# Three one-head PSUM banks each for maxima and scores, and another order of the first transfers

## What was changed

The maxima get a third bank, and the scores go from two pairs of banks to three single banks (six banks in all, as before). Each score matmul raises the semaphore, and one exponential over 512 columns follows each. In the lead-in, the values of item 0 are projected right behind its queries, at steps 29 and 30 of item -2 (they were at steps 9 and 10 of item -1); the context of item 1 is loaded ahead of the first query stack, and behind the first key stack as before; and of the first two stacks every second transfer is issued by ScalarE's queue, the others by SyncE's. The key stack's buffer is still taken over once the last score of the item two before is done, counted in units of 64.

```diff
--- before.py
+++ after.py
@@ -128,7 +128,8 @@
                 (22, "y", 0), (24, "y", 1), (25, "raw", 1), (29, "negmax", 0), (31, "raw", 2)],
 }
 
-FIRST = [(2, "k", 0), (3, "k", 1), (14, "xnT", 0), (18, "xnT", 1), (24, "q", 0), (26, "q", 1)]
+FIRST = [(2, "k", 0), (3, "k", 1), (14, "xnT", 0), (18, "xnT", 1), (24, "q", 0), (26, "q", 1), (29, "v", 0),
+         (30, "v", 1)]
 FIRST_K_AT = 4
 
 NORM_AT = {"cross": 6, "mixture": 0}
@@ -158,6 +159,7 @@
     q_part, k_part = part_terms()
     ROWS = HD * len(q_part)
     LEAD = 12
+    BANKS = 3
     x_sb, ident, identb, own_rows = G["x"], G["ident"], G["identb"], G["own"]
     with Phase(nc, name) as ph:
         shapes = {"wk": [P, C, D], "wq": [P, C, D], "bqk": [P, 2, C], "wv": [P, C, D], "bv": [P, D], "bo": [P, D],
@@ -213,8 +215,8 @@
         gpart = ph.sb("gpart", [P, TILES], F32)
         ffo = ph.sb("ffo", [P, 2, D], F32)
 
-        ps_max = ph.ps("ps_max", [P, 2, S], F32)
-        ps_sc = ph.ps("ps_sc", [P, 4, S], F32)
+        ps_max = ph.ps("ps_max", [P, BANKS, S], F32)
+        ps_sc = ph.ps("ps_sc", [P, BANKS, S], F32)
         ps_out = ph.ps("ps_out", [P, S], F32)
         ps_t = ph.ps("ps_t", [P, S], F32)
 
@@ -256,7 +258,7 @@
                 return [(Item(0), w, c) for m, w, c in FIRST if m == n]
             near = [q.plus(k) for k in (-1, 0, 1, 2)]
             return [(x, w, c) for x in near if x.there for m, w, c in TURNS[x.kind]
-                    if m == n and q.number + shift(w, c) == x.number]
+                    if m == n and q.number + shift(w, c) == x.number and (x.later or w != "v")]
 
         def occupant(q, n):
 
@@ -280,6 +282,12 @@
                     i = copy(stack[ROWS:ROWS + 8, 4 * g:4 * g + 4, kt * P:(kt + 1) * P], own_rows[ROWS:ROWS + 8])
             return i
 
+        def stack_rows(engine, q, here, part_of, stack, r):
+
+            engine.dma_start(stack[q.parity][HD * r:HD * r + HD, :, :],
+                             scratch[here, part_of[r]].rearrange("c (h d) s -> d (c h) s", d=HD)
+                             ).then_inc(stack_in, 16)
+
         @block.sync
         def _(sp):
             def context(q):
@@ -295,10 +303,9 @@
 
             def stacked(q, here, part_of, stack):
 
-                for r, part in enumerate(part_of):
-                    sp.dma_start(stack[q.parity][HD * r:HD * r + HD, :, :],
-                                 scratch[here, part].rearrange("c (h d) s -> d (c h) s", d=HD)
-                                 ).then_inc(stack_in, 16)
+                for r in range(len(part_of)):
+                    if q.later or r % 2 == 0:
+                        stack_rows(sp, q, here, part_of, stack, r)
 
             def parts_to_scratch(here, parts, done):
                 sp.dma_start(scratch[here].rearrange("t c p s -> p (t c) s"),
@@ -311,22 +318,19 @@
                     parts_to_scratch(1, qparts, q_out)
                     sp.wait_ge(k_out, nxt.count(16, 16))
                     if nxt.number >= 2:
-                        sp.wait_ge(score_ps, nxt.plus(-2).count(STEPS, STEPS))
+                        sp.wait_ge(score_ps, nxt.plus(-2).count(64, 64))
                     stacked(nxt, 0, k_part, kstack)
-                if q.number == -1:
-                    sp.wait_ge(q_out, nxt.count(16, 16))
-                    stacked(nxt, 1, q_part, qstack)
                 if ahead.there and ahead.cross and ahead.later:
                     if nxt.cross:
                         sp.wait_ge(taken["v"], nxt.count(2, 2))
                     context(ahead)
+                if nxt.there:
+                    sp.wait_ge(q_out, nxt.count(16, 16))
+                    stacked(nxt, 1, q_part, qstack)
                 if q.number == -1:
                     for b in range(2, SEQS):
                         load_sequence(sp, T, G, b)
                     load_weights("L0f", "mixture")
-                if q.number >= 0 and nxt.there:
-                    sp.wait_ge(q_out, nxt.count(16, 16))
-                    stacked(nxt, 1, q_part, qstack)
                 if q.number == SEQS + 1:
                     sp.wait_ge(taken["y"], Item(SEQS - 1).count(2, 2))
                     load_weights("L1x", "cross")
@@ -476,7 +480,7 @@
             def maximum(q, unit):
                 head, t = unit // 4, unit % 4
                 dve.wait_ge(max_ps, q.count(64, unit + 1))
-                V.tensor_reduce(maxes[:, t, head:head + 1], ps_max[:, unit % 2, :], AX.X,
+                V.tensor_reduce(maxes[:, t, head:head + 1], ps_max[:, q.count(64, unit) % BANKS, :], AX.X,
                                 ALU.max).then_inc(max_taken, 1)
 
             def negated(q, g):
@@ -655,11 +659,13 @@
                 act.wait_ge(sp_step, 6)
 
             def exponentials(q, n):
-                act.wait_ge(score_ps, q.count(STEPS, n + 1))
                 if n % 2 == 0 and (q.later or n >= 4):
                     act.wait_ge(probs_used, q.count(STEPS // 2, n // 2 - 1))
-                nc.scalar.activation(probs[:, n % 4], ps_sc[:, 2 * (n % 2):2 * (n % 2) + 2, :], ACT.Exp,
-                                     scale=HD ** -0.5).then_inc(probs_ready, 1)
+                for j in range(2):
+                    at = q.count(64, 2 * n + j)
+                    act.wait_ge(score_ps, at + 1)
+                    nc.scalar.activation(probs[:, n % 4, j], ps_sc[:, at % BANKS, :], ACT.Exp,
+                                         scale=HD ** -0.5).then_inc(probs_ready, 1)
 
             def take_out(q, g):
 
@@ -694,6 +700,11 @@
             def steps(q):
                 prev = q.plus(-1)
                 ahead = q.plus(2)
+                if q.number == -1:
+                    for here, part_of, stack, out in ((0, k_part, kstack, k_out), (1, q_part, qstack, q_out)):
+                        act.wait_ge(out, 16)
+                        for r in range(1, len(part_of), 2):
+                            stack_rows(act, Item(0), here, part_of, stack, r)
                 if ahead.there and ahead.later and ahead.seq == 0:
                     weights_here(act, ahead)
                 for n in range(STEPS):
@@ -728,28 +739,28 @@
                 if not q.later and n == 0 and j == 0:
                     pe.wait_ge(even_own_ready, 1)
                     pe.wait_ge(odd_own_ready, 1)
-                if j == 0 and (q.later or n >= 2):
-                    pe.wait_ge(probs_ready, q.count(STEPS, n - 1))
+                at = q.count(64, 2 * n + j)
+                if at >= BANKS:
+                    pe.wait_ge(probs_ready, at - BANKS + 1)
                 head = 4 * g + 2 * pair + j
-                i = nc.tensor.matmul(ps_sc[:, 2 * (n % 2) + j, :], kstack[q.parity][:, head, kt * P:(kt + 1) * P],
-                                     qstack[q.parity][:, head, :], start=True, stop=True)
-                if j == 1:
-                    i.then_inc(score_ps, 1)
+                nc.tensor.matmul(ps_sc[:, at % BANKS, :], kstack[q.parity][:, head, kt * P:(kt + 1) * P],
+                                 qstack[q.parity][:, head, :], start=True, stop=True).then_inc(score_ps, 1)
 
             def for_maximum(q, unit):
                 head, t = unit // 4, unit % 4
                 if unit == 0:
                     pe.wait_ge(stack_in, q.count(192, 192))
-                if q.later or unit >= 2:
-                    pe.wait_ge(max_taken, q.count(64, unit - 1))
-                nc.tensor.matmul(ps_max[:, unit % 2, :], qstack[q.parity][0:ROWS, head, t * P:(t + 1) * P],
+                at = q.count(64, unit)
+                if at >= BANKS:
+                    pe.wait_ge(max_taken, at - BANKS + 1)
+                nc.tensor.matmul(ps_max[:, at % BANKS, :], qstack[q.parity][0:ROWS, head, t * P:(t + 1) * P],
                                  kstack[q.parity][0:ROWS, head, :], start=True, stop=True).then_inc(max_ps, 1)
 
             def values(q, pairs, waited):
 
                 g, kt = pairs // 8, pairs % 8 // 2
                 if not waited:
-                    pe.wait_ge(probs_ready, q.count(STEPS, pairs + 2))
+                    pe.wait_ge(probs_ready, q.count(64, 2 * pairs + 4))
                 if kt == 0 and (g >= 1 or q.later):
                     pe.wait_ge(out_taken, q.count(4, g))
                 for j in range(4):
```

## The program it belongs to

```python
x = x + _L0_xattn_ref(_layernorm(x), ctx, ctx, ...)   # keys and values from a context
x = x + _L0_ffn_ref(_layernorm(x), ...)               # keys and values from x, gated heads
x = x + _L1_xattn_ref(_layernorm(x), ctx, ...)        # keys and values from the context
...
# inside each, for every sequence and head (512 x 16 queries, keys, values)
energy = jnp.einsum('nqhd,nkhd->nhqk', qh, kh)
attn = jax.nn.softmax(energy / math.sqrt(d), axis=-1)
out = jnp.einsum('nhql,nlhd->nhqd', attn, vh)
```

## Baseline

| what | value |
| --- | --- |
| time, median of 3 runs | 4552.01 us (4549.38 to 4552.75) |
| the profiled execution's own time | 4549.59 us |
| its span | 4547.6 us |
| TensorE matmul busy | 4283.4 us (94%) |
| TensorE weight load busy | 2379.6 us (52%) |
| VectorE busy | 2994.0 us (66%) |
| ScalarE busy | 2515.0 us (55%) |
| row maxima (VectorE, L479), 1536 | 988.6 us, 685 ns each |
| exponentials (ScalarE, L661), 768 | 778.0 us, 1026 ns each |
| maximum matmuls (TensorE, L745), 1536 | 590.7 us, 385 ns each |
| score matmuls (TensorE, L734), 1536 | 523.0 us, 382 ns each |
| first key stack, six transfers issued by SyncE | from 32.35 us on, 4.03 us of issue |
| first query stack, six transfers issued by SyncE | from 36.95 us on, 7.93 us of issue |

### Profiler output for the unedited kernel

How to read it: one execution, slowest core, us unless ns; L and a number is a source line. 1 busy time by engine, 2 the same in 40 slices (tenths; PEclk the granted TensorE clock), 3 DMA queues, 4 the chain that set the end, 5 groups by cost and what they waited for, 6 DMA issues and landing times. The chain is left out here.

```text
span 4547.6 us, 65866 instructions
## 1 busy us (share of the span) xinstructions
PE 4283.4 (94%) x23716; PEld 2379.6 (52%) x23750; DVE 2994.0 (66%) x7431; ACT 2515.0 (55%) x5640; POOL 810.0 (18%) x550
## 2 busy tenths in 40 slices
PE   5999999999999998779898999999999998999999
PEld 2333343433333333458544666666666666556555
DVE  4777677777677775978685676776766666344333
ACT  2666666656566666543464767677776766111111
POOL 2323335353323220532100000000000000000000
PEclk7999999999999999899898999999999999999999
DMA  7464463535354550100101110101101001000000
GB/s 141 73 86 74 61 84 68 70 56 75 54 83 68 76 84 23 42 10 19 75 1 33 31 32 26 36 27 31 31 27 36 29 29 69 8 5 5 10 5 10
DMA packets 182839, 204.92 MB, mean 45 GB/s; under 512 B 44651, under 2 KB 165099, under 8 KB 180854
## 3 DMA queue, kind: packets, MB, share of 16 engines
q1 hardware_dynamic: 182518, 200.72, 24.2%
HBM read 139.90 MB, written 60.78 MB: 44 GB/s over the span
## 5 line engine op out<-in xcount | busy, mean ns | idle before, releaser
L479 DVE TENSOR_REDUCE L0x_maxes<-L0x_ps_max 128x1 f32<-128x512 f32 x1536 | 988.6, 685 | 297.4 <-PE L0x_ps_max L745 296.1
L661 ACT ACTIVATE L0x_probs<-L0x_ps_sc 128x1024 f32<-128x1024 f32 x768 | 778.0, 1026 | 421.7 <-PE L0x_ps_sc L734 416.0
L745 PE MATMUL L0x_ps_max<-L0x_kstack,L0x_qstack 96*128 96x512 bf16 x1536 | 590.7, 385 | 27.3 <-DVE L0x_maxes L479 22.6
L2736 ACT ACTIVATE L3x_pexp<-L3x_ps,L3x_nmax 128x77 f32<-128x77 f32 (+2 forms) x1536 | 601.3, 433 | 0.0
L734 PE MATMUL L0x_ps_sc<-L0x_qstack,L0x_kstack 104*128 104x512 bf16 x1536 | 523.0, 382 | 11.0 <-ACT L0x_probs L661 6.5
L2618 DVE TENSOR_REDUCE L3x_nmax<-L3x_ps 128x2 f32<-128x154 f32 (+2 forms) x768 | 346.6, 507 | 241.8 <-PE L3x_ps L2849 239.4
L756 PE MATMUL L0x_ps_out<-L0x_probs,L0x_vpad 128*32 128x512 f32 x3072 | 411.5, 608 | 9.0 <-ACT L0x_heads_raw L669 8.6
L2744 ACT COPY L3x_pT<-L3x_ps 128x512 f32<-128x512 f32 x512 | 275.1, 593 | 225.8 <-PE L3x_ps L2857 225.4
L2236 ACT ACTIVATE L3f_act_g<-L3f_ps_gu 128x512 f32<-128x512 f32 x128 | 76.4, 597 | 542.1 <-PE L3f_ps_gu L2282 542.0
L745 PEld LDWEIGHTS L0x_ps_max<-L0x_kstack,L0x_qstack 96*128 96x128 bf16 x1536 | 149.1, 97 | 418.0 <-DVE L0x_maxes L479 322.2
L2634 DVE TENSOR_SCALAR L3x_pexp<-L3x_pexp,L3x_rsum 128x77 f32<-128x77 f32 (+2 forms) x1536 | 358.1, 307 | 6.8
(11 more groups left out here) (377 smaller groups left out, 6778.1 us busy)
## 6 DMA issues: line engine op xcount, KB each, us to landing
L0x_kstack<-parts_scratch SPq DMA_DIRECT2D x144, 256.0 KB, 10.0
L0x_qstack<-parts_scratch SPq DMA_DIRECT2D x144, 256.0 KB, 14.8
parts_scratch<-L0x_kparts SPq DMA_DIRECT2D x24, 768.0 KB, 3.7
parts_scratch<-L0x_qparts SPq DMA_DIRECT2D x24, 768.0 KB, 5.0
rel_scratch<-L3x_rel_e SPq DMA_DIRECT2D x32, 408.0 KB, 2.4
L3x_rel_d<-prob_scratch SPq DMA_DIRECT2D x32, 408.0 KB, 3.1
L0x_kv_in<-in_ctxT SPq DMA_DIRECT2D x16, 512.0 KB, 4.5
L3x_rel_t<-rel_scratch SPq DMA_DIRECT2D x32, 154.0 KB, 2.4
```

Of the source, the lines that this page charges most:

```text
L479: V.tensor_reduce(maxes[:, t, head:head + 1], ps_max[:, unit % 2, :], AX.X, ALU.max).then_inc(max_taken, 1)
L661: nc.scalar.activation(probs[:, n % 4], ps_sc[:, 2 * (n % 2):2 * (n % 2) + 2, :], ACT.Exp, scale=HD ** -0.5).then_inc(probs_ready, 1)
L745: nc.tensor.matmul(ps_max[:, unit % 2, :], qstack[q.parity][0:ROWS, head, t * P:(t + 1) * P], kstack[q.parity][0:ROWS, head, :], start=Tru ...
L2736: i = nc.scalar.activation(pexp[:, n % 4, e, a:b], ps[:, SB + 2 * (n % 2) + e, a:b], ACT.Exp, bias=nmax[:, n % 4, s, e:e + 1], accum_out=s ...
```

## On the chip

The edit hardly moved the run time (-0.45%).

The changed kernel takes 4531.05 us (median of 6 runs, 4529.04 to 4536.93) against 4552.41 us of the kernel before in the same session. The ratio is 0.9955, 95% interval 0.9944 to 0.9966: faster by 0.45%, about 20.5 us. Forecast were 42 us.

What follows compares the result with a forecast made beforehand. TensorE, in program order and nearly always busy, was taken as the bound, held mainly by weight loads waiting for VectorE. 4552 - 55 + 24 - 11 = 4510 us, 8 times in 10 between 4445 and 4562.

Steps and rivals of the forecast that it cites:

- 55 us from the third bank for maxima: 24 attention items: third bank removes much of TensorE's weight-load wait for VectorE; 2.3 of 3.5 us an item return, 55 us.
- 24 us for scores in three banks with split exponentials: Attention items: fourth score behind each 1.86 us copy waits for an exponential; about 1 us an item charged, 24 us.
- 11 us from the start: Kernel start: context ahead of query stacks and two issuing queues; keys fit under the wait, stacks land sooner; 11 us gained.
- The strongest way to the other side: Attention items: ScalarE becomes the limit, 4.3 us an item reach TensorE, third bank returns little; about 4616 us; slower: 0.18.
- the 134 ns estimated: ScalarE's exponentials: one of 1024 columns (1026 ns) becomes two of 512, about 1160 ns; 4.3 us more per item.

## Review

### Why the waits that vanished gave so little time

Two stretches of the traces show it. In the kernel before, 420 to 432 us (timeline, as above):

```profile
422.65 0.38 PE L734 MATMUL L0x_ps_sc<-L0x_qstack,L0x_kstack 104*128 104x512 bf16 x1
...
422.94 0.10 PEld L745 LDWEIGHTS L0x_ps_max<-L0x_kstack,L0x_qstack 96*128 96x128 bf16 x1 [0.41 <-DVE L0x_maxes L479]
422.95 0.39 PE L745 MATMUL L0x_ps_max<-L0x_kstack,L0x_qstack 96*128 96x512 bf16 x1
...
423.18 0.38 PE L734 MATMUL L0x_ps_sc<-L0x_qstack,L0x_kstack 104*128 104x512 bf16 x1
423.60 0.10 PEld L745 LDWEIGHTS L0x_ps_max<-L0x_kstack,L0x_qstack 96*128 96x128 bf16 x1 [0.54 <-DVE L0x_maxes L479]
423.60 0.39 PE L745 MATMUL L0x_ps_max<-L0x_kstack,L0x_qstack 96*128 96x512 bf16 x1
...
429.14 1.07 PE L756 MATMUL L0x_ps_out<-L0x_probs,L0x_vpad 128*32 128x512 f32 x8 [0.20 <-ACT L0x_heads_raw L669]
...
430.14 0.10 PEld L745 LDWEIGHTS L0x_ps_max<-L0x_kstack,L0x_qstack 96*128 96x128 bf16 x1 [0.84 <-DVE L0x_maxes L479]
430.14 0.39 PE L745 MATMUL L0x_ps_max<-L0x_kstack,L0x_qstack 96*128 96x512 bf16 x1
```

Matmuls of 512 columns start 0.22 us apart here (granted clock 1.00) when nothing holds them, though each record is 0.38 us long. So the wait of 0.41 us cost 0.08 us (422.65 to 422.95) and that of 0.54 us cost 0.20 us (423.18 to 423.60). The one of 0.84 us behind the values cost nothing: the values' matmuls are at work all that time, and the matmul behind them starts equally late in the changed kernel, where the same waits stand (19.0 us in 23 waits, 0.83 us each). One of them, at 365.36 in the next stretch, has the same 0.84 us with nothing waited for at all. Waits of 0.84 us are 30 of the 97 in 300 to 600 us before the change, and about half of their 51.7 us. Summed over 230 to 510 us from the starts, maxima behind a score came 7.9 us late before the change and 1.3 us after it. The weight loads' waits for VectorE in the same stretch had come to 48.3 us before.

The Trainium skill says in "Perfetto Trace Analysis", Identifying the Most-Contended Engine, that the busy share of matmuls is not a good measure of how close a kernel is to the roofline, because matmuls are pipelined. This trace agrees that they are pipelined: records of 0.38 us start 0.22 us apart.

In the changed kernel, 352 to 366 us:

```profile
360.32 1.86 ACT L680 CAST L0x_qstack<-L0x_ps_t 8x2048 bf16<-8x2048 f32 x1
...
361.71 0.38 PE L746 MATMUL L0x_ps_sc<-L0x_qstack,L0x_kstack 104*128 104x512 bf16 x1
...
362.20 3.04 ACT L667 ACTIVATE L0x_probs<-L0x_ps_sc 128x512 f32<-128x512 f32 x6
362.85 0.10 PEld L746 LDWEIGHTS L0x_ps_sc<-L0x_qstack,L0x_kstack 104*128 104x128 bf16 x1 [1.26 <-ACT L0x_probs L667]
362.85 0.39 PE L746 MATMUL L0x_ps_sc<-L0x_qstack,L0x_kstack 104*128 104x512 bf16 x1 [0.76 <-ACT L0x_probs L667]
...
365.36 0.10 PEld L756 LDWEIGHTS L0x_ps_max<-L0x_kstack,L0x_qstack 96*128 96x128 bf16 x1 [0.84 <-issue]
```

While ScalarE copies the negated maxima for 1.86 us, three scores fill the three banks, and the fourth stands until the first exponential behind the copy is done, here 0.76 us in which no matmul runs. The second score of a pair came 0.1 us late in all before the change in 230 to 510 us, and 8.0 us after it: 7.9 us more, against the 6.6 us that the maxima gave back.

### The experiments

The first four shared their runs of the kernel before (4550.89 us), the last two theirs (4553.53 us).

**The start alone.** The new order of the first transfers, banks and exponentials as before.

```diff
-    BANKS = 3
...
-        ps_max = ph.ps("ps_max", [P, BANKS, S], F32)
-        ps_sc = ph.ps("ps_sc", [P, BANKS, S], F32)
+        ps_max = ph.ps("ps_max", [P, 2, S], F32)
+        ps_sc = ph.ps("ps_sc", [P, 4, S], F32)
... (and the exponentials, scores and waits that go with them)
```

> Only the new order of the first transfers, with the banks as they were (two for maxima, two pairs for scores, one exponential per pair). Theory 1, the start makes the whole gain and the banks cancel out: the first exponential comes 17.06 us earlier after the change than before it, so this takes about 4552 - 17 = 4535 us. Rival, the banks earn it and the earlier start is given back by the end of the attention items: about 4548 us or more.

Measured: 4537.38 us, ratio 0.9971 [0.9962, 0.9981], a gain of 13.2 us. Its first exponential is 11.8 us earlier than before, and its lead at the last item is still 12.1 us: the start's gain is kept whole to the end, and it is about two thirds of the result, not all of it. The start has three parts: the place of the context, the second issuing queue and the early values. The last was not run by itself; the values' projection ended at 38.06 us before and at 38.32 us after the change, so their new place in the program brought no earlier end in these two executions.

**Two banks for maxima again.** The changed kernel with three banks for scores alone.

```diff
+    MAX_BANKS = 2
...
-                if at >= BANKS:
-                    pe.wait_ge(max_taken, at - BANKS + 1)
-                nc.tensor.matmul(ps_max[:, at % BANKS, :], ...
+                if at >= MAX_BANKS:
+                    pe.wait_ge(max_taken, at - MAX_BANKS + 1)
+                nc.tensor.matmul(ps_max[:, at % MAX_BANKS, :], ...
```

> The changed kernel with two banks for maxima again, scores still in three single banks with an exponential each. Theory 1, the third bank for maxima does return time, and the scores' three banks cost as much: the matmuls for maxima behind a score waited 7.9 us in 280 us before the change and 1.3 us after it, 1.65 us an item, so this is slower than the changed kernel by 24 x 1.65 = 40 us if the two waits add, about 4570 us, and by at least 20 us if they partly overlap. Rival, the waits of the weight loads were hidden under other matmuls and never cost anything: 4531 us, as the changed kernel.

Measured: 4552.31 us, ratio 1.0003 [0.9994, 1.0013]. With the start's gain in it, it is where the kernel before was: the scores' banks and split exponentials cost 14.6 us (1.0003 against 0.9971), and the third bank for maxima returns 21.9 us (1.0003 against 0.9955). That is the lower of the two figures expected, for waits that partly overlap. Five items of the first layer take 351.9 us here, 348.5 us in the changed kernel and 347.3 us with the start alone: there the third bank returns 0.7 us an item, and the scores' side costs 0.9 us. Summed from the starts of all TensorE's matmuls over four items of that layer (items 2 to 5, 281.6 us here and 278.9 us in the changed kernel), the third bank takes 7.3 us from the maxima behind a score. Other matmuls that wait for ScalarE give 4.6 us back: 1.7 us at the scores, 1.4 us at the values, whose bank ScalarE empties, and 1.5 us at work in the shared bank behind the values. The late second scores are there with two banks for maxima already, 7.4 us more than with the start alone: they are the price of the three score banks. Its waits, 300 to 600 us, stand on both sides:

```profile
PEld L0x_ps_max L757 <- DVE L0x_maxes L484: 47.9, 102, 1.0
PEld L0x_ps_sc L747 <- ACT L0x_probs L668: 13.9, 22, 1.1
```

**A short copy of the negated maxima, in the changed kernel.** From the third item on the copy fills one of four heads.

```diff
-                nc.scalar.copy(qstack[q.parity][ROWS:ROWS + 8, 4 * g:4 * g + 4, :],
-                               ps_t[ROWS:ROWS + 8, :].unsqueeze(1).broadcast_to([8, 4, S])
+                heads = 1 if q.number >= 2 else 4
+                nc.scalar.copy(qstack[q.parity][ROWS:ROWS + 8, 4 * g:4 * g + heads, :],
+                               ps_t[ROWS:ROWS + 8, :].unsqueeze(1).broadcast_to([8, heads, S])
```

> The changed kernel in which the copy of the negated maxima goes to one of four heads from the third item on (the other heads keep the rows of the first two items), so that it is much shorter than 1.86 us. Theory 1, what the three score banks cost is the second score of a pair that waits behind this copy (0.62 to 0.72 us at steps 6, 22 and 30 of each item after the change): these waits vanish, 22 x 2.0 = 44 us less, about 4487 us. Rival, the cost is spread over all the exponentials, as each pair now takes ScalarE 0.18 us longer: little moves, 4520 us or more.

Measured: 4485.37 us, ratio 0.9858 [0.9843, 0.9873]. Groups and waits, 300 to 600 us:

```profile
L681 ACT CAST L0x_qstack<-L0x_ps_t 8x512 bf16<-8x512 f32 x17 | 9.8, 578 | 0.8 <-PE L0x_ps_t L820 0.5
```

```profile
PEld L0x_ps_max L757 <- DVE L0x_maxes L483: 20.0, 25, 0.8
...
PEld L0x_ps_sc L747 <- ACT L0x_probs L667: 7.1, 18, 0.5
```

The copy takes 578 ns in place of 1857 ns. The scores' late starts at steps 6, 22 and 30 shrink from 0.62 to 0.72 us to at most 0.12 us, and an item of the first layer takes 66.8 us in place of 69.7 us, with the split exponentials unchanged. The short copy also takes some 5.1 us of work off ScalarE in each item (four copies, 1.28 us shorter each), and no run cuts the copy in pieces with its work kept. That the length of the single copy counts, and not the work, rests on where the late starts lay: behind the copies, at three steps of 32.

**The same short copy with the old banks.** The same edit in the kernel that has the start alone.

> The same short copy of the negated maxima with the banks as they were and the new order of the first transfers. Theory 1: with four score banks little waited behind this copy (0.41 us an item, at step 7), so only some 10 us are gained, about 4525 us, and the three banks of each kind are then ahead by some 38 us. Rival, the shorter copy helps both kernels alike, through the shared bank or through ScalarE's time: the two stay within 10 us of each other.

Measured: 4518.75 us, ratio 0.9930 [0.9916, 0.9945]; an item of the first layer takes 68.3 us. Here the shorter copy is worth 18.7 us (0.9930 against 0.9971), more than the 10 us expected, and with the new banks 44.2 us (0.9858 against 0.9955). So the new banks are ahead by 32.8 us behind a short copy, and by 7.3 us behind the long one, where the two intervals overlap. The rival, that both gain alike, falls.

```profile
L678 ACT CAST L0x_qstack<-L0x_ps_t 8x512 bf16<-8x512 f32 x17 | 9.8, 578 | 0.4
```

```profile
PEld L0x_ps_max L754 <- DVE L0x_maxes L482: 52.2, 108, 1.0
```

What is left in its waits is the maxima's, and no wait of a score for ScalarE shows among them.

**The context behind the query stack again.** Values early and two queues as in the change.

```diff
+                if q.number == -1:
+                    sp.wait_ge(q_out, nxt.count(16, 16))
+                    stacked(nxt, 1, q_part, qstack)
                 if ahead.there and ahead.cross and ahead.later:
...
-                if nxt.there:
+                if nxt.there and q.number >= 0:
                     sp.wait_ge(q_out, nxt.count(16, 16))
                     stacked(nxt, 1, q_part, qstack)
```

> The changed kernel with the second context loaded behind the first query stack again, as before the change; values of the first item early, and two queues, as in the change. Theory 1, the start's gain is the context's place: the keys of the second item, some 8 us of TensorE, stand between the context's landing and the first maximum, so the first maximum comes at about 70 us in place of 60.89, and the time is 4531 + 9 = 4540 us. Rival, the gain is the two queues, by which the stacks land sooner: within 3 us of 4531.

Measured: 4539.97 us, ratio 0.9968 [0.9957, 0.9979]: 5.9 us of the gain lost by the ratios, whose intervals overlap. Its timeline:

```profile
41.84 1.28 SPq L287 DMA_DIRECT2D L0x_qstack<-parts_scratch  x3
41.84 1.36 ACTq L287 DMA_DIRECT2D L0x_qstack<-parts_scratch  x3
43.16 0.46 SPq L294 DMA_DIRECT2D L0x_kv_in<-in_ctxT  x1
...
60.24 3.75 PE L782 MATMUL L0x_ps_t<-L0x_kv_in,L0x_wk_cross 128*128 128x512 f32 x4 [13.80 <-DMA L0x_kv_in<-in_ctxT]
...
68.35 0.95 PE L759 MATMUL L0x_ps_max<-L0x_kstack,L0x_qstack 96*128 96x512 bf16 x3
```

The key projections wait for the context again, and the first maximum starts at 68.35, 7.5 us later than in the changed kernel. Single executions differ here: in the five traces that have the change's whole start, the first maximum begins between 57.27 and 62.41 us. Both this run and the next lie outside that range.

**One queue again.** All first stacks issued by SyncE, the context ahead.

```diff
-                    if q.later or r % 2 == 0:
+                    if True:
                         stack_rows(sp, q, here, part_of, stack, r)
...
-                        for r in range(1, len(part_of), 2):
-                            stack_rows(act, Item(0), here, part_of, stack, r)
```

> The changed kernel with all twelve transfers of the first stacks issued by SyncE again, the context still ahead of the query stack. Theory 1, the place of the context makes nearly all of the start's gain: the six query transfers are all issued some 7 us later at most, part of which the transfers' own time hides, so 0 to 4 us are lost, 4531 to 4535 us. Rival, two queues make the gain: the first maximum slips by about 10 us, and the time is 4541 us.

Measured: 4535.22 us, ratio 0.9958 [0.9941, 0.9975], by time not to be told from the changed kernel. Its profiled execution, 4540.99 us, was the slowest of its four, and there the first maximum slipped by 10.2 us:

```profile
39.78 0.45 SPq L294 DMA_DIRECT2D L0x_kv_in<-in_ctxT  x1
40.28 10.01 SPq L287 DMA_DIRECT2D L0x_qstack<-parts_scratch  x6
58.87 3.75 PE L774 MATMUL L0x_ps_t<-L0x_kv_in,L0x_wk_cross 128*128 128x512 f32 x4 [12.67 <-DMA L0x_kv_in<-in_ctxT]
71.08 0.13 PEld L751 LDWEIGHTS L0x_ps_max<-L0x_kstack,L0x_qstack 96*128 96x128 bf16 x2 [6.53 <-DMA L0x_qstack<-parts_scratch]
```

Here the stack, not the context, comes last. So the time says theory 1 and the trace its rival; what the second queue is worth in the whole time stays open, between nothing and some 10 us.

The time of issue isn't what the second queue saves. On one queue all six query transfers were issued by 50.29 us, before the first of them landed at 59.85; they then landed 2.2 us apart, the last at 71.04. On two queues they landed 1.3 us apart, from 53.78 to 60.36. The times from issue to landing (least, median, most), first on one queue and then on two:

```profile
DMA to landing us min/median/max: 19.6/23.1/24.7
```

```profile
DMA to landing us min/median/max: 11.6/14.6/17.3
```

The Trainium skill, in "DMA: Bandwidth & Descriptors", Issuing engines are not separate DMA queues, says that issuing from a second engine saves only the time of issue, as all transfers run on the same DMA engines. These two traces don't agree: 1.3 us between landings against 2.2 us is a faster transfer, not only an earlier issue. All five traces with the change's whole start show 1.3 to 1.4 us, and the kernel before, on one queue, 2.2 us.

### Why the prediction was right in direction and wrong in size

It forecast 42 us of gain in three terms: 55 us from the third bank for maxima, less 24 us for scores in three banks with split exponentials, and 11 us from the start. Measured are 20.5 us.

**The main cause of the outcome is the start.** With the new order of the first transfers alone, and banks and exponentials as they were, the kernel gained 13.2 us (4537.38 us, ratio 0.9971, interval 0.9962 to 0.9981). The first maximum starts at 60.89 us in place of 73.71 us. The mechanism was forecast: the second item's context (the input of its keys) had landed behind the query stack, so that its key projections, from 65.60 us on, stood ahead of the first maximum. With the context put behind the stacks again the first maximum started 7.5 us later, and 5.9 us of the gain went by the ratios (0.9968 against 0.9955, whose intervals overlap). The other half of the pair is the stacks themselves: with one issuing queue they held the first maximum until 71.08 us in the profiled execution, though the median time of that kernel, 4535.22 us, can't be told from the changed one's. In the changed kernel the context no longer holds the projections: it landed at 51.05 us, and they start at 54.51 us, when ScalarE is through with 8.39 us of filling extra rows of the key stack and has emptied their bank. The term of 11 us was a little small.

**The term that failed is that of the third bank for maxima: 55 us forecast, 21.9 us measured** (the changed kernel with two banks for maxima took 4552.31 us, ratio 1.0003, against 0.9955). The bank did what was said: the weight loads' wait for VectorE fell from 51.7 us to 19.0 us in 300 us. What was wrong is the step from that wait to lost time, 97 waits of 0.53 us less 0.38 us hidden each, 3.5 us an item, of which 2.3 us were to come back. The mean mixed two kinds. The long ones, 0.84 us behind the values' matmuls, are 30 of the 97; they cost nothing, and 22 of them are still there after the change. Of the others, one of 0.41 us cost 0.08 us and one of 0.54 us cost 0.20 us. Read from the starts of the matmuls, which follow each other in 0.22 us when free, the loss was 7.9 us in 280 us, about 2 us an item; 6.6 us of the 7.9 us came back at these places. But in the first layer only 0.7 us an item stayed returned (five items took 351.9 us with two banks for maxima and 348.5 us with three).

**Part of what came back was waited off again, at ScalarE.** The scores' side was seen in kind (the fourth score behind each 1.86 us copy of the negated maxima waits for an exponential) and charged with 24 us. By itself it cost 14.6 us: that is what the kernel lost from the start alone to the start with three score banks, split exponentials and two maxima banks (4537.38 to 4552.31 us; 0.9 us an item in the first layer, near the 1 us charged). The sum had no term for what else waits for ScalarE: TensorE's matmuls run in program order, and when they no longer wait for VectorE they come to ScalarE sooner. With the score banks as changed, the third bank for maxima took 7.3 us of late starts from the maxima in four items of the first layer, and 4.6 us came back elsewhere: 1.7 us at the scores, 1.4 us at the values and 1.5 us at work in the shared bank. Both parts of the change together left that layer as it was: maxima 7.9 to 1.3 us late, second scores 0.1 to 8.0 us in 280 us, and five items took 347.4 us before and 348.5 us after. With the copy cut to a quarter (578 ns in place of 1857 ns) the new banks were ahead of the old by 32.8 us by the ratios (4485.37 against 4518.75 us); with the full copy by 7.3 us, and there the intervals overlap.

**The strongest way to the other side didn't come.** It was that ScalarE becomes the limit, at 4616 us. ScalarE isn't the limit by its work: two exponentials of 512 columns take 182 ns longer than one of 1024, more than the 134 ns estimated, and yet it still idles 59.2 us in 300 us for scores. What the late starts point to is its bursts, as they lie behind the 1.86 us copies; that the work saved by the short copy has no part in its gain is not shown.

**Not settled:** the second layer, where items differ by 1 to 3 us within one execution and between kernels. From item 9 to item 17 the changed kernel took 604.4 us against 608.8 us before, but the same banks took 608.6 us in the execution with the context behind the stacks, so that this gain belongs to the banks is not shown. The lead-in from the first maximum to the first score is another place, 19.3 us with the old banks and the new start, and 16.0 us after the change; TensorE's granted clock differed between these stretches as well (0.79 against 0.89 from 60 to 90 us; the second key projection, ahead of the first maximum, took 3.78 us in the one and 1.98 us in the other), so the bank's share in it is not known. Ahead of the first maximum no bank is used yet, and still the executions of the five kernels that share this start, with other banks or another copy, began it between 57.27 and 62.41 us: a difference of a few us at the start, read from one trace each, shows nothing by itself.

### What to carry to other kernels

Price a wait of a weight load by the starts of the matmuls around it, not by the wait: only what exceeds the usual spacing is lost, and waits behind long matmuls may be free. When buffers are moved from one consumer to another, look at the longest single instruction that the loser's engine does in between (here 1.86 us), not at its mean load, and expect that an engine in program order finds the next wait sooner. In a lead-in, order transfers by what the first long chain needs, and then look for what holds that chain next (here ScalarE's row filling, which the change left in its place).

### What the hardware showed that was not expected

- ScalarE's cost by columns: the copy of 8 rows took 1857 ns for 2048 columns and 578 ns for 512, and an exponential over 128 rows 1026 ns for 1024 and 604 ns for 512.
- Six transfers of a stack took 10.01 us to issue on one queue while earlier ones were under way, and three on each of two queues 1.29 and 1.36 us. They also landed faster on two queues: 1.3 us apart (53.78 to 60.36 us) against 2.2 us on one (59.85 to 71.04 us).
- TensorE's granted clock in 60 to 90 us was 0.70 in the kernel before, where TensorE had stood idle 22.50 us just ahead, and 0.89 in the changed one, which had begun its projections at 54.51; both stretches mix the two levels of 1.2 and 2.4 GHz.
